# Wider small products, softmax sums spread by DMA, and a new order of steps in a 32-image, four-layer attention kernel

## The chip, the cores and the metric

The kernel runs on one core of one Trainium2 chip. The core has a matrix engine (TensorE, PE in the profile, with its weight loads as PEld), VectorE (DVE), ScalarE (ACT), GpSimd (POOL), and SyncE (SP), which here issues all DMA transfers. The engines run their own instruction lists and meet at semaphores. The metric is the time of one launch over all 32 images, in microseconds (us); less is better.

## The reference

Each image has 128 channels and 1024 pixels. It goes through four layers:

```python
x = _L0_conv_ref(x, ...)   # group norm of 8 groups, attention with one head, projection, + normed input
x = _L1_conv_ref(x, ...)   # group norm of 32 groups, attention with 8 heads of 16 channels, + input
x = _L2_conv_ref(x, ...)   # instance norm, attention with one head, + input
x = _L3_conv_ref(x, ...)   # linear attention
```

Layers 0 and 2 form 1024 x 1024 scores over 128 channels, take a softmax over the keys and multiply with v. Layer 1 does it for eight heads. The core of layer 3 has no softmax:

```python
Qn = _l2_norm(Q).transpose(0, 2, 1)
Kn = _l2_norm(K)
tailor_sum = 1.0 / (N + jnp.einsum('bnc,bc->bn', Qn, Kn.sum(-1) + EPS))
matrix = jnp.einsum('bmn,bcn->bmc', Kn, V)
matrix_sum = V.sum(-1)[:, :, None] + jnp.einsum('bnm,bmc->bcn', Qn, matrix)
return gamma * matrix_sum * tailor_sum[:, None, :]
```

## The kernel before

An image lies in SBUF as 128 partitions (channels) by 1024 elements (pixels), worked on in two halves of 512 pixels or eight tiles of 128. The work of an image is cut into some fifty kinds of steps, each a function of one engine with a few instructions: `f_` steps belong to layers 0 and 2 (the argument `layer` tells which), `p_`, `m_`, `s_` and `o_` to layer 1, `t_` to layer 3. `g_`, `p_` and `i_` also name the three norms.

The order is written out by a table. `TIME` gives each step of an image a number, `PERIOD` is the distance of two images in the same unit. All steps of all images are sorted by `i * PERIOD + TIME`, and `play` has each engine run its own steps in that sequence. The numbers are not waited for: only the sequence that they give counts, and several images are in flight at once. `FIRST` and `FINAL` could shift the first and last three images; both hold zeros.

In the middle TensorE has, per image: scores of layers 0 and 2 (`f_scores`, three passes with split operands into `P_SC`), products with v (`f_pv` into `P_FULL`), maxima of rows (`f_max` and for the heads `m_max`, both into `P_MAX`, read by VectorE in `f_max_read` and `m_max_read`), scores of heads (`s_scores` into `P_HEAD`, read by ScalarE in `s_exp`), products of heads with v (`s_pv` into `P_ACC`), and all smaller products, which share one PSUM tile, `P_CHAIN`. Each step that writes `P_CHAIN` waits until the reader of the step before has left it (`chain_free`, `chain_left`); the readers' sequence comes from the same table.

TensorE runs a matmul in a tile form that its number of rows and columns sets. A product of 128 x 128 uses the full array. Heads' maxima and scores use 63 or 64 rows, products of heads with v 17 columns. `m_turn` turns a group's maxima with 32 columns. In layer 3 `t_matrix` and `t_turn` have 17 columns and `t_ksum` and `t_out` 17 rows. `o_spread` uses 16 rows, `f_spread` 2.

The softmax of layers 0 and 2 ends as follows. GpSimd adds the eight exponentials of a half into `fsum` (`f_add`); `f_sums` on TensorE adds over partitions for both halves at once; `f_row` (ScalarE) copies four rows to `cw`; `f_gather` (DMA) spreads the 1024 sums over 128 partitions; `f_recip` (VectorE) takes reciprocals of 8 elements a partition and splits each in two parts; `f_return` (DMA) brings the two parts back as rows of `zrow`; `f_spread` (TensorE, two products, one for each half) spreads the row over all partitions; `f_divide` (VectorE) multiplies `f_num` by it in PSUM and, in layer 0, adds the residual and writes `x_1`, whose last write frees `x_in` for the load of the next image. In layer 2, `f_out` (GpSimd, line 785) adds the residual, once an image.

## Time and profile before

| | us |
|---|---|
| median of 3 runs | 6110.75 (6108.04 to 6114.91) |
| profiled execution, span | 6119.0 |
| TensorE busy | 5733.8 (94%) |
| VectorE busy | 4583.2 (75%) |
| ScalarE busy | 4154.7 (68%) |
| GpSimd busy | 3432.1 (56%) |

The profiled execution is one launch; its rows add up to its own span, which is 8 us above the median. Busy time of TensorE is what its matmuls cover, with ends that are modelled, so starts are the safer readings. A granted clock of 1.00 is 2.4 GHz, and lower figures for a stretch are a mean of that and 1.2 GHz.

### The profile page before, as it was taken

What the parts mean: (1) busy time and instruction counts of PE and PEld (TensorE: products, weight loads), DVE (VectorE), ACT (ScalarE), POOL (GpSimd) and SP (SyncE); (2) the same over time, 40 slices, a digit from 0 to 9 for tenths busy, and PEclk for the clock granted to TensorE, in tenths of its full rate; (3) what the DMA queues carried; (4) which work ended last, traced back from release to release, by engine and by line L of the source; (5) the groups of instructions that cost most, each with busy time, mean ns of one, the idle gap of its engine ahead of it and who ended that gap; (6) DMA issues with size and microseconds to landing.
All of it is one profiled execution on the core that took longest, in us unless ns stands there. A gap on an engine that the chain in (4) does not pass through costs nothing.

```text
span 6119.0 us, 81671 instructions
## 1 busy us (share of the span) xinstructions
PE 5733.8 (94%) x28818; PEld 2703.8 (44%) x28818; DVE 4583.2 (75%) x5748; ACT 4154.7 (68%) x5764; POOL 3432.1 (56%) x2739
## 2 busy tenths in 40 slices
PE   5789999999999999999999999999999999999885
PEld 2334444444444444444444444444444444444332
DVE  2677777877877778777777787777778777778642
ACT  2367777777777776777777777777777777777652
POOL 4336565556665655665555666555566655556333
PEclk7799999999999999999999999999999999999986
DMA  1011111011101101110101110110111011111100
GB/s 34 7 27 24 25 25 26 21 31 28 31 19 30 27 21 31 28 28 23 26 21 31 28 31 19 31 26 21 31 28 30 20 26 24 28 31 28 23 10 8
DMA packets 103479, 154.22 MB, mean 25 GB/s; under 512 B 63776, under 2 KB 66080, under 8 KB 102944
## 3 DMA queue, kind: packets, MB, share of 16 engines
q1 hardware_dynamic: 103072, 149.00, 10.9%
q8 instruction: 230, 3.77, 0.2%
q14 instruction: 177, 1.45, 0.1%
HBM read 18.13 MB, written 16.78 MB: 6 GB/s over the span
## 4 chain that ended last, share of the span: by engine, by line
PE 76%; DVE 15%; ACT 3%; issue 2%; POOL 1%; DMA 1%; SPq 1%; POOLq 0%; DVEq 0%; ACTq 0%
PE p_chain L1257 17%; PE p_max L1257 16%; PE p_sc L1257 12%; PE p_full L1257 11%; PE p_acc L1257 11%; PE p_head L1257 9%; DVE mx_half L1064 8%; DVE f2mx L1059 3%; ACT p L928 2%; DVE fp L1113 1%; DVE f0mx L1059 1%; ACT exact L835 0%; DVE x L1163 0%; POOL fsum L779 0%; DVE f_num L1131 0%
## 5 line engine op out<-in xcount | busy, mean ns | idle before, releaser
L1064 DVE TENSOR_REDUCE mx_half<-p_max 128x2 f32<-128x1024 f32 x2048 | 2508.6, 1225 | 882.7 <-PE p_max L1257 868.6
L928 ACT ACTIVATE p<-p_head 128x1024 f32<-128x1024 f32 x2048 | 2093.7, 1022 | 1001.0 <-PE p_head L1257 915.0
L758 POOL TENSOR_TENSOR fp_lo<-fp,fp_hi 128x512 fp32r<-128x512 f32 x1024 | 1319.8, 1290 | 866.7 <-ACT fp L892 866.5
L779 POOL TENSOR_TENSOR fsum<-fsum,fp 128x512 f32<-128x512 f32 x768 | 988.2, 1287 | 270.2 <-ACT fp L892 270.0
L1257 PE MATMUL p_acc<-p,v 128*17 128x512 f32 x8192 | 1080.0, 602 | 7.1 <-ACT p L928 7.0
L1257 PE MATMUL p_max<-ks,qs 63*128 63x512 f32 x4096 | 972.0, 471 | 79.5 <-DVE mx_half L1064 57.4
L1257 PE MATMUL p_head<-qs,ks 64*128 64x512 f32 x4096 | 966.0, 467 | 30.4 <-ACT p L928 17.9
L890 ACT ACTIVATE fp_hi<-fp 128x512 fp32r<-128x512 f32 x1024 | 642.8, 628 | 371.9 <-DVE fp L1113 293.6
L1257 PEld LDWEIGHTS p_max<-ks,qs 63*128 63x128 f32 x4096 | 386.8, 186 | 776.1 <-DVE mx_half L1064 614.4
L1257 PEld LDWEIGHTS p_head<-qs,ks 64*128 64x128 f32 x4096 | 385.9, 185 | 749.4 <-issue 412.2
L892 ACT ACTIVATE fp<-fp 128x512 f32<-128x512 f32 x1024 | 632.8, 618 | 0.0
L1059 DVE TENSOR_REDUCE f0mx<-p_max 128x1 f32<-128x1024 f32 x256 | 313.4, 1224 | 176.3 <-PE p_max L1257 176.2
L1113 DVE TENSOR_TENSOR fp<-p_sc,cw 128x512 f32<-128x512 f32 x512 | 349.2, 682 | 71.3 <-POOL fsum L779 30.3
L1059 DVE TENSOR_REDUCE f2mx<-p_max 128x1 f32<-128x1024 f32 x256 | 312.6, 1221 | 103.8 <-PE p_max L1257 103.8
L1113 DVE TENSOR_TENSOR fp<-p_sc,f_shifts 128x512 f32<-128x512 f32 x512 | 349.8, 683 | 53.4 <-PE p_sc L1257 29.3
L775 POOL TENSOR_TENSOR fsum<-fp 128x512 f32<-128x512 f32 x128 | 165.5, 1293 | 333.7 <-ACT fp L892 333.6
L1257 PEld LDWEIGHTS p_acc<-p,v 128*17 128x17 f32 x8192 | 139.0, 95 | 333.3 <-issue 314.5
L1257 PE MATMUL p_sc<-f0q_hi,f0k_hi 128*128 128x512 f32 x512 | 254.4, 497 | 13.3 <-DVE fp L1113 10.2
L1257 PE MATMUL p_sc<-f2q_hi,f2k_hi 128*128 128x512 f32 x512 | 245.8, 480 | 16.4 <-DVE fp L1113 16.2
L1257 PE MATMUL p_full<-fp_hi,f2v_hi 128*128 128x512 f32 x512 | 231.9, 453 | 5.7 <-POOL fp_lo L758 4.5
L1257 PE MATMUL p_full<-fp_hi,f0v_hi 128*128 128x512 f32 x512 | 232.8, 455 | 3.3 <-POOL fp_lo L758 3.3
L1257 PE MATMUL p_max<-f2k_hi,f2q_hi 128*128 128x512 f32 x512 | 189.4, 451 | 35.2 <-DVE f2mx L1059 25.0
(189 smaller groups left out, 8135.5 us busy)
## 6 DMA issues: line engine op xcount, KB each, us to landing
qs<-cq_hi SPq DMA_DIRECT2D x128, 256.0 KB, 4.7
ks<-ck_hi SPq DMA_DIRECT2D x128, 256.0 KB, 4.7
x_in<-x_dram SPq DMA_DIRECT2D x32, 512.0 KB, 3.4
qs<-cq_lo SPq DMA_DIRECT2D x64, 256.0 KB, 4.4
ks<-ck_lo SPq DMA_DIRECT2D x64, 256.0 KB, 5.1
out_dram<-x SPq DMA_DIRECT2D x32, 512.0 KB, 2.9
o<-o SPq DMA_DIRECT2D x256, 32.0 KB, 2.0
zrow<-rz SPq DMA_DIRECT2D x128, 16.0 KB
```

Of the source, the lines that this page charges most:

```text
L758: pool.tensor_tensor(fp_lo[u % 2][:, :], fp[u % 2][:, :], f32(fp_hi[u % 2][:, :]), ALU.subtract).then_inc(f.plo, 1)
L775: pool.tensor_tensor(dst, fp[(u - 1) % 2][:, :], fp[u % 2][:, :], ALU.add)\
L779: pool.tensor_tensor(dst, dst, fp[u % 2][:, :], ALU.add).then_inc(f.sum, 1)
L890: act.activation(fp_hi[u % 2][:, :], fp[u % 2][:, :], ACT.Exp, scale=float(C) ** -0.5).then_inc(f.p, 1)
L892: act.activation(fp[u % 2][:, :], fp[u % 2][:, :], ACT.Exp, scale=float(C) ** -0.5).then_inc(f.pexact, 1)
L928: act.activation(p1[slot][:, 2 * pr:2 * pr + 2, :], P_HEAD[:, :].rearrange("p (e n) -> p e n", e=2), ACT.Exp, scale=float(DH) ** -0.5).the ...
L1059: dve.reduce_max(f_mx[layer][:, v:v + 1], P_MAX[:, :], AX.X).then_inc(sem.max_read, 1)
L1064: dve.reduce_max(mx_half[:, pr, :, t, kh], P_MAX[:, :].rearrange("p (e n) -> p e n", e=2), AX.X)\
L1113: dve.tensor_tensor(fp[u % 2][:, :], P_SC[:, :], f_shifts[u // T][:, :], ALU.add)\
L1257: return pe.matmul(dst, lhsT, rhs, start=start, stop=stop)
```

## The change

There are three parts, and a new table.

First, small products are made wide enough for the full array. `WIDE` is 65. `t_matrix` and `t_turn` take 65 columns of zero-padded or neighbouring operands instead of 17, `t_out` and `t_ksum` 65 rows; the rows beyond 17 of `ma` are multiplied by zero (`first`). `m_turn` takes 65 columns (`mx1` is padded), `o_spread` 128 rows (`spread_r` and `zrow` are zeroed at the start). The sign of the maxima moves from a negative identity matrix to the readers (`m_neg` multiplies by -1, `f_less` subtracts), so the packed weights that are loaded are 1972 columns wide instead of 2356. Heads' maxima, scores and products with v keep their form.

Second, the sums of layers 0 and 2 are spread by DMA. `f_sums` works once per half (four products of 128 columns), `f_recip` takes the reciprocal of the four rows straight from `P_CHAIN`, and `f_return` issues four DMAs per half, each of which writes one row of 128 values to 128 partitions of `fsum` (64 KB). `f_divide` reads `fsum`. `f_row`, `f_gather` and `f_spread` are gone. `f_add` may write the first sum of a half only when the other layer's divide of the same half is through (`f.div`).

Third, steps of the norms that had one name on two engines have now two (`g_var` and `g_root`, and so on), with times of their own. `TIME` is new, `PERIOD` is 179.716 in place of 205.571, and the first three and the last three images have tables of their own (`EARLY`, `LATE`).

The tables are left out of this diff; it has one line of each kind.

```diff
-PERIOD = 205.571
+WIDE = HALF_C + 1
+
+PERIOD = 179.716
...
-FIRST = [0.000, 0.000, 0.000]
-FINAL = [0.000, 0.000, 0.000]
+EARLY = [
+    dict(load=[184.26],
...
-        spread_r = sb("spread_r", [SPREAD, C], F32R)
+        spread_r = sb("spread_r", [C, C], F32R)
+        first = sb("first", [WIDE, 1])
...
-            def f_gather(b, layer):
+            def f_return(b, h, layer):
                 f = full(layer)
-                sp.wait_ge(sem.chain, chain_left("f_row", b, layer))
-                sp.dma_start(f_zt[layer][:, :], sums4[0::32, :]).then_inc(f.zt, 16)
...
+                sp.wait_ge(sem.chain, chain_left("f_recip", b, h, layer))
+                for j in range(4):
+                    part = slice(h * HALF + j * C, h * HALF + (j + 1) * C)
+                    row = f_rz[32 * j:32 * j + 1, h, :].rearrange("a (x n) -> a x n", x=1)
+                    sp.dma_start(fsum[:, part], row.broadcast_to([1, C, C])).then_inc(f.row[h], 16)
...
+                if kt == 1 and layer == 0:
+
+                    after(pool, (sem.f2.div, b.shift(-3), PER.f_div, h + 1),
+                          (sem.f0.div, b.shift(-1), PER.f_div, h + 1))
...
-                act.activation(ma[:, :], P_CHAIN[0:D3 + 1, 0:C + 1], ACT.Copy).then_inc(sem.chain, 1)
+                act.activation(ma[:, :], P_CHAIN[0:WIDE, 0:C + 1], ACT.Copy,
+                               scale=first[:, :]).then_inc(sem.chain, 1)
...
-                dve.tensor_copy(neg[:, g, :], P_CHAIN[0:G1 * T, 0:C]).then_inc(sem.chain, 1)
+                dve.tensor_scalar(neg[:, g, :], P_CHAIN[0:G1 * T, 0:C], -1.0, None, ALU.mult).then_inc(sem.chain, 1)
...
+                dve.reciprocal(f_rz[:, h, :], P_CHAIN[0:97, 0:C]).then_inc(sem.chain, 1)
...
-                dve.tensor_tensor(f_num[:, q], f_num[:, q], P_CHAIN[:, :], ALU.mult)\
-                   .then_inc(sem.chain, 1)
+                dve.tensor_tensor(f_num[:, q], f_num[:, q], fsum[:, q], ALU.mult)\
+                   .then_inc(f.div, 1)
...
-                mm(P_CHAIN[0:G1 * T, 0:C], mx1[:, g, :], mat("neg_ident")).then_inc(sem.m_t, 1)
+                mm(P_CHAIN[0:WIDE, 0:C], mx1[:, g, :], mat("ident")).then_inc(sem.m_t, 1)
...
-                mm(P_CHAIN[:, :], spread_r[:, :], zrow[0:SPREAD, half(h)]).then_inc(sem.o_rb, 1)
+                mm(P_CHAIN[:, :], spread_r[:, :], zrow[:, half(h)]).then_inc(sem.o_rb, 1)
...
                 for j in range(4):
-                    part = slice(j * N // 4, (j + 1) * N // 4)
-                    last = mm(P_CHAIN[32 * j:32 * j + 1, 0:N // 4], ones[:, 0:1], fsum[:, part])
+                    part = slice(h * HALF + j * C, h * HALF + (j + 1) * C)
+                    last = mm(P_CHAIN[32 * j:32 * j + 1, 0:C], f32(ones_r[:, 0:1]), fsum[:, part])
...
-                    last = mm(P_CHAIN[0:D3 + 1, tile(t)], t_dn[:, 4 * h + t, :], mat("ident"))
+                    wide = slice((D3 + 1) * (4 * h + t), (D3 + 1) * (4 * h + t) + WIDE)
+                    last = mm(P_CHAIN[0:WIDE, tile(t)], t_dn_flat[:, wide], mat("ident"))
```

Where work moves is seen in three places of the order. The first is TensorE at the start, image 0 in layer 0: `p_max<-f0k_hi,f0q_hi` are its maxima, two products to a tile; `p_chain<-cw,x_in` make v; `f_diag` is the base of the shift, `p_sc` the scores. Before:

```order
L1257 MATMUL p_chain<-x_in,cw 128x512 x4
L1257 MATMUL p_max<-f0k_hi,f0q_hi 128x512 x2
L1257 MATMUL p_chain<-cw,x_in 128x128 x4
L1257 MATMUL p_max<-f0k_hi,f0q_hi 128x512 x2
L1257 MATMUL p_chain<-cw,x_in 128x128 x4
L1257 MATMUL p_max<-f0k_hi,f0q_hi 128x512 x12
L1257 MATMUL p_chain<-f_diag,ones_r 128x512
L1257 MATMUL p_sc<-f0q_hi,f0k_hi 128x512
```

And with the change:

```order
L1928 MATMUL p_chain<-x_in,cw 128x512 x4
L1928 MATMUL p_max<-f0k_hi,f0q_hi 128x512 x2
L1928 MATMUL p_chain<-cw,x_in 128x128 x4
L1928 MATMUL p_max<-f0k_hi,f0q_hi 128x512 x2
L1928 MATMUL p_chain<-cw,x_in 128x128 x4
L1928 MATMUL p_max<-f0k_hi,f0q_hi 128x512 x2
L1928 MATMUL p_sc<-f0q_hi,f0k_hi 128x512
L1928 MATMUL p_sc<-f0q_lo,f0k_hi 128x512
L1928 MATMUL p_sc<-f0q_hi,f0k_lo 128x512
L1928 MATMUL p_max<-f0k_hi,f0q_hi 128x512 x4
L1928 MATMUL p_chain<-f_diag,ones_r 128x512
```

All eight tiles of maxima stood ahead of the base and the first scores. Now three tiles stand ahead of the first scores and five ahead of the base, the others among the scores.

The second place is SyncE around the load of an image (`x_in<-x_dram`), in the steady part. `fsum<-f_rz` and `zrow<-f0rz` return sums, `out_dram<-x` stores an older image, `qs` and `ks` are operands of the heads. Before:

```order
L632 DMA qs<-neg 2x16x128
L653 DMA zrow<-rz 4x32x32 x2
L659 DMA f0zt<-cw 128x1x8
L668 DMA zrow<-f0rz 1x128x8 x2
L612 DMA x_in<-x_dram 128x1024
L632 DMA qs<-neg 2x16x128
L625 DMA qs<-cq_hi 32x2x1024
L627 DMA ks<-ck_hi 32x2x1024
```

And with the change:

```order
L1338 DMA zrow<-rz 4x32x32 x2
L1317 DMA qs<-neg 2x16x128
L1347 DMA fsum<-f_rz 128x1x128 x4
L1351 DMA out_dram<-x 128x1024
L1297 DMA x_in<-x_dram 128x1024
L1347 DMA fsum<-f_rz 128x1x128 x4
L1310 DMA qs<-cq_hi 32x2x1024
L1312 DMA ks<-ck_hi 32x2x1024
```

The gather (`f0zt<-cw`) and the return of two rows are replaced by two sets of four broadcasts, and the load stands directly behind a store.

The third place is TensorE at the end, the last image from the sums of layer 2 on. Before:

```order
L1257 MATMUL p_chain<-fsum,ones 1x256 x4
L1257 MATMUL p_chain<-zrow,ones_r 128x512 x2
L1257 MATMUL p_chain<-cw,x 128x160 x8
L1257 MATMUL p_chain<-tm,ka 17x129 x8
L1257 MATMUL p_chain<-cw,ma 128x17
L1257 MATMUL p_chain<-cw,t_dn 17x128 x8
L1257 MATMUL p_chain<-tm,ma 128x512 x2
```

And with the change:

```order
L1928 MATMUL p_chain<-fsum,ones_r 1x128 x4
L1928 MATMUL p_chain<-cw,x 128x160 x8
L1928 MATMUL p_chain<-tm,ka 65x129 x8
L1928 MATMUL p_chain<-cw,ma 128x17
L1928 MATMUL p_chain<-cw,t_sq 65x128 x8
L1928 MATMUL p_chain<-tm,ma 128x512 x2
```

The two products that spread the sums are gone, the four that add the second half have 128 columns instead of 256 for both halves, and the products of layer 3 are 65 wide instead of 17.

## Rows read from the trace of the kernel before

**Rows 1.** The page: busy time, share of the span and instructions of each engine.

```profile
PE 5733.8 (94%) x28818; PEld 2703.8 (44%) x28818; DVE 4583.2 (75%) x5748; ACT 4154.7 (68%) x5764; POOL 3432.1 (56%) x2739
```

**Rows 2.** Table of windows: microseconds, busy time per engine, granted clock, DMA share.

```profile
core 0: us, PE busy (x) PEld busy (x) DVE busy (x) ACT busy (x) POOL busy (x), PEclk, DMA share, GB/s
0.00:200.00 200.00, 110.30 (x272) 56.19 (x272) 66.37 (x104) 48.59 (x80) 77.44 (x75) 0.71 0.11 28
200.00:400.00 200.00, 164.35 (x766) 67.52 (x765) 133.69 (x148) 109.35 (x143) 70.83 (x59) 0.91 0.06 12
1600.00:5000.00 3400.00, 3299.19 (x16959) 1563.83 (x16951) 2694.43 (x3374) 2438.89 (x3386) 2006.72 (x1595) 1.00 0.12 26
...
6000.00:6119.00 119.00, 70.15 (x199) 39.49 (x198) 28.59 (x45) 28.50 (x50) 51.02 (x39) 0.66 0.02 9
```

**Rows 3.** Line 785, f_out on GpSimd: whole span, then 1200 to 5500 us.

```profile
L785 POOL TENSOR_TENSOR x<-f_num,x x32: 2337/2392/2402, 548.6 to 6084.6; 128x1024 f32<-128x1024 f32 x32
...
L785 POOL TENSOR_TENSOR x<-f_num,x x24: 2381/2392/2402, 1269.6 to 5422.4; 128x1024 f32<-128x1024 f32 x24
```

**Rows 4.** Timeline of TensorE, steady stretch: start, length, instruction.

```profile
3011.46 0.40 PE L1257 MATMUL p_full<-fp_hi,f2v_lo 128*128 128x512 f32 x1
3011.79 0.50 PE L1257 MATMUL p_max<-ks,qs 63*128 63x512 f32 x2
...
3012.45 0.50 PE L1257 MATMUL p_sc<-f2q_hi,f2k_hi 128*128 128x512 f32 x1
3012.78 0.40 PE L1257 MATMUL p_sc<-f2q_lo,f2k_hi 128*128 128x512 f32 x1
3013.02 0.40 PE L1257 MATMUL p_sc<-f2q_hi,f2k_lo 128*128 128x512 f32 x1
```

**Rows 5.** Timeline of TensorE around one spread of layer 0.

```profile
3071.06 0.50 PE L1257 MATMUL p_chain<-zrow,ones_r 2*128 2x512 f32 x1
3071.49 0.50 PE L1257 MATMUL p_head<-qs,ks 64*128 64x512 f32 x2
```

**Rows 6.** Groups of TensorE by shape: busy, mean ns, idle time ahead.

```profile
L1257 PE MATMUL p_chain<-cw,x_in 128*128 128x128 f32 x512 | 70.2, 282 | 0.7 <-ACT exact L867 0.6
L1257 PE MATMUL p_chain<-cw,t_dn 128*17 128x128 f32 x512 | 68.4, 278 | 2.7 <-DVE t_dn L1215 1.9 <-ACT tm L946 0.8
```

**Rows 7.** Timeline of all engines, close of layer 0 of image 0.

```profile
100.72 0.61 PE L1257 MATMUL p_chain<-fsum,ones 128*1 128x256 f32 x8 [3.34 <-POOL fsum L779]
...
106.97 0.79 PE L1257 MATMUL p_chain<-zrow,ones_r 2*128 2x512 f32 x1 [2.13 <-DMA zrow<-f0rz]
...
111.00 0.35 SPq L612 DMA_DIRECT2D x_in<-x_dram  x1
```

**Rows 8.** Timeline of TensorE, maxima of layer 0 of image 0.

```profile
50.37 1.22 PE L1257 MATMUL p_max<-f0k_hi,f0q_hi 128*128 128x512 f32 x2 [1.31 <-DVE f0mx L1059]
52.91 1.22 PE L1257 MATMUL p_max<-f0k_hi,f0q_hi 128*128 128x512 f32 x2 [1.32 <-DVE f0mx L1059]
```

**Rows 9.** Timeline of TensorE, between image 0's layer 1 and image 1's statistics.

```profile
133.02 2.07 PE L1257 MATMUL p_chain<-cw,hx 128*128 128x128 f32 x8 [0.69 <-ACT v L874]
135.87 0.56 PE L1257 MATMUL p_chain<-g_mv,cw 128*128 128x2 f32 x2 [0.78 <-ACT v L874]
```

**Rows 10.** Groups of VectorE by shape: busy, mean ns, idle time ahead.

```profile
L1064 DVE TENSOR_REDUCE mx_half<-p_max 128x2 f32<-128x1024 f32 x2048 | 2508.6, 1225 | 882.7 <-PE p_max L1257 868.6
...
L1006 DVE BATCH_NORM_STATS2 p_bn<-x 128x6 f32<-128x512 f32 x32 | 21.9, 684 | 0.1
...
L1144 DVE RECIPROCAL rz<-zt 128x32 f32<-128x32 f32 x64 | 21.8, 341 | 16.6 <-DMA zt<-o 16.3
...
L1119 DVE RECIPROCAL f2rz<-f2zt 128x8 f32<-128x8 f32 x32 | 6.2, 193 | 18.2 <-DMA f2zt<-cw 18.2
```

**Rows 11.** DMA issues of the page: count, KB each, us to landing.

```profile
x_in<-x_dram SPq DMA_DIRECT2D x32, 512.0 KB, 3.4
...
o<-o SPq DMA_DIRECT2D x256, 32.0 KB, 2.0
```

## What the change is predicted to do

> **What bounds the kernel now.** I read the busy times first. TensorE is busy 5733.8 of 6119.0 us, 94% [rows 1], and no other engine is near: in the table of windows, over 1600 to 5000 us, VectorE works 2694 of 3400 us, ScalarE 2439, GpSimd 2007, and TensorE 3299.19 at a granted clock of 1.00 [rows 2]. So in the middle an image costs what TensorE has to do for it, plus what it stands idle. The pace is in the row of f_out, the one GpSimd addition per image that closes layer 2: 24 of them between 1269.6 and 5422.4 us, 23 steps in 4152.8 us, or **180.56 us an image** [rows 3]. The window holds 3400 / 180.56 = 18.83 images, and its idle TensorE time is 3400 - 3299.19 = 100.8 us, so **5.35 us an image** stand idle and 175.2 are work.
>
> Then I read the ends. In the first 400 us TensorE is busy 110.30 and 164.35 us, so **125.4 us idle**, and the granted clock is 0.71 and 0.91 of full speed [rows 2]. In the last 119 us it is busy 70.15, **48.9 us idle**, clock 0.66 [rows 2]. There are too few images in flight there to fill the engine: a chain of one image sets the time. That gives three separate sums: 28 steady images, the front, the end.
>
> **The pace: what TensorE has to do.** The change widens the small products of layer 3, the turn of the maxima and the spread of layer 1, so that they run in the full tile form. Two prices decide what that is worth. The first is the wider product itself: four matmuls with 128-wide weights take 282 ns each, four with 17-wide weights 278 [rows 6]. The columns streamed are what is paid for, so widening costs nothing. The second is a change of tile form between neighbours. In the timeline around 3011 us (rows of 128 x 512 products start to start) a full-form product followed by a full-form one takes 0.23 to 0.24 us (3012.78 to 3013.02); the last before a change takes 0.33 (3011.46 to 3011.79), the first after one 0.33 (3012.45 to 3012.78) [rows 4]. So each change costs about 0.2 us, half ahead of it and half behind it.
>
> It is tempting to multiply: 14 small blocks an image are widened or removed (four spreads of layers 0 and 2, two of layer 1, two turns of the maxima, and six blocks of layer 3), each with two changes. But a small block that stands next to another small-form block (the heads' scores and maxima and the products with v, all still narrow) has no full-form neighbour, and a widened block put between them now makes two changes where there were fewer. What counts is the number of neighbours of unlike form in TensorE's order. Counted over the images 8 to 24 it is 177 an image before and 175 after. The widening alone so brings 2 x 0.2 = 0.4 us.
>
> The other part is the end of a softmax in layers 0 and 2. Before, the sums went over ScalarE, a gather, VectorE, a return by DMA, and then two TensorE products per layer that spread one row over 128 partitions. Such a block takes 0.43 us to the next start (3071.06 to 3071.49) [rows 5], of which 0.2 are its two changes. Four an image are removed: 4 x 0.23 = 0.92 us. The sums themselves stream as many columns as before (eight products of 128 for four of 256). Together 0.92 + 0.4 = **1.3 us an image**, and 28 images make **36 us**.
>
> What is added lies on other engines. VectorE now takes the reciprocal of 128 elements a row straight from the sums: 32 elements take 341 ns and 8 take 193 [rows 10], a slope of 6.2 ns an element, so about 0.93 us, four times an image, in place of two short ones with their casts: some 2.6 us more in an engine that idles (3400 - 2694) / 18.83 = 37 us an image [rows 2]. SyncE issues 16 broadcasts of 64 KB an image where there were six small transfers. Each lands between what 32 KB take (2.0 us) and 512 KB take (3.4) [rows 11], nearer to the first: 2.1. In the middle these are off the path as long as the next image's work is queued on TensorE, which 94% says it is. If that cover goes, each layer's close is a wait of the 4.9 us computed below, twice an image.
>
> The bounds of the pace: had the idle 5.35 us gone too, 6.65 us an image; if the new order loses as much as it saves, 0. The idle time is made of waits for VectorE's reads of maxima and for transfers; the order changes them, and the trace of before can't say in which direction. I take neither gain nor loss for it.
>
> The timeline shows a change at some 0.2 us [rows 4], nothing like the length of a product. The Trainium skill, in "TensorEngine Tiling (Array Packing)", Key Properties, says that a change of tiling mode drains TensorE; the trace agrees in kind, at 0.2 us, and a reader who went by the rule alone would count two changes saved for each of the 14 blocks and arrive at the third rival below.
>
> **The front.** Image 0 runs alone. Three steps can be priced. The maxima loop of layer 0 runs at 2.54 us a tile (50.37 to 52.91) [rows 8], and before, all eight tiles came ahead of the first shift and scores; now the first scores follow the third and the shift the fifth: 3 x 2.54 = 7.6 us. The close of layer 0 took from the sums at 100.72 to the spread at 106.97, 6.25 us, and to the load of the next x_in at 111.00, 10.3 us [rows 7]. The new one is 0.5 for the sums, 0.93 reciprocal, up to four issues of 0.35 (the SyncE issue at 111.00 lasted that) and 2.1 landing, 4.9: 1.4 us less. Then the products for v of layer 1, two blocks of 2.85 us on the slow clock (133.02 to 135.87) [rows 9], stood ahead of image 1's first statistics; they now stand behind its q and k: 5.7 us. That is 15 us that I can name, the lower bound. The upper bound is all idle time of the first 400 us, 125. Beyond the named steps, images 0 to 2 have times of their own, so work of image 1 can fall into image 0's gaps. Each of the chain's own waits (maxima, exponentials, DMA round trips) stays, though, so not all of it can be filled. I take half, **60 us**.
>
> **The end.** By the same reasoning the last three images have an order of their own; image 31's close of layer 2 saves the 1.4 us of above, the lower bound; the upper one is the 48.9 us idle of the last stretch. Layer 3 of the last image is a chain with nothing beside it, which no order shortens. I take half, **25 us**.
>
> **The sum.** 36 + 60 + 25 = 121 us less than the profiled span of 6119.0: 5998. The median of the runs, 6110.75, is 8 us below that span, so the time is **5990 us**. With the bounds: 36 + 15 + 1 = 52 gives 6059, and 36 + 125 + 49 = 210 gives 5901.
>
> **The rivals.**
> First, the ends stay as they are: the chain of one image sets them, and an order can't shorten a chain. Only the 36 us remain: 6119 - 36 - 8 = 6075. For it: the first layer's rows are a strict chain, the slow clock stays. Against it: image 1 was held up by steps that did not depend on it. Chance 0.09.
> Second, the idle 5.35 us of the middle go as well: 28 x 6.65 = 186, with the ends 271, so 5840. Against it: the other engines' waits have not become shorter. Chance 0.04.
> Third, every widened block is rid of its two changes: 14 x 0.4 + 0.92 = 6.5 us an image, 28 x 6.5 = 182, with the ends 267, so 5844. The count of 175 speaks against it. Chance 0.03.
> Fourth, **slower**: the load of x_in. Before, in SyncE's order it stood behind the return of layer 0's sums, and VectorE had five reads of layer 2's maxima, six of layer 1's and the statistics of x_1 between the last write of x_1, which frees x_in, and the first statistics of the next image: eleven reads of 1.2 us alone are 13 us. Now the load stands directly behind the store of an older image, which waits for that image's layer 3, and VectorE has only two reads of maxima (1.225 each), two statistics of 0.684 and some small ones, about 5 us, ahead of the statistics that need x_in [rows 10]. The load takes 3.4 us [rows 11]: a cover of 1.4 us or so. If the store's wait ends late, VectorE stands still at the statistics, with the reads of the heads' maxima behind it, and TensorE with them. It decides from 133 / 29 = 4.6 us an image, where it eats the 121 and another 12; at 6 us an image it gives 6119 - 121 + 174 - 8 = 6164. For it: the thin cover. Against it: the store belongs to an image three places older, whose layer 3 waits for TensorE alone. Chance 0.07.
> Fifth, the change does not do what it says for the time: the new order's waits eat the 1.3 us an image and the ends stay, 6111. Chance 0.04.
>
> **How the numbers follow.** The forecast has 0.73. The range reaches from the upper gain of the ends (5901) over the case of the ends that stay (6075), with ten us for its own uncertainty: 5900 to 6085. The other four cases, 0.18, are left out. A difference under 0.2%, 12 us, can't be told from none in a measurement of this kernel. Faster by more than that are forecast, first, second and third rival: 0.89; the fifth is within it: 0.04; slower: 0.07.
>
> **What would show it.** In the changed kernel's trace: the steps of f_out should be 179.3 us apart (181 or more: the fourth or fifth rival; 174: the second or third). TensorE's work an image, by the same window, should be about 174 us, and its idle time still near 5. The first f_out should come at 490 to 535 instead of 548.6, the last one 34 us or less ahead of the end. The widened products should still take 0.28 us. If the statistics of x_in wait for a DMA by more than a microsecond an image, the fourth rival has begun. The prediction is wrong if TensorE's work an image moves by more than 2 us either way, or if the front gives more than the 125 us that were idle.

## The result: 13.5% slower, and where the time went

The changed kernel takes 6940.41 us (median of 4 runs, 6938.90 to 6944.19), the kernel before 6112.82 in the same measurement: a ratio of 1.1354, with a 95% interval of 1.1338 to 1.1370. The forecast was 5990, with a range of 5900 to 6085. It missed in size and in sign.

The busy times of the changed kernel's page, against [rows 1]: TensorE is still the busiest engine, but its share has fallen from 94% to 86%.

```profile
PE 5954.2 (86%) x29202; PEld 2800.9 (40%) x29202; DVE 4760.2 (69%) x5685; ACT 4146.7 (60%) x5700; POOL 3436.9 (50%) x2742
```

The rows of f_out, over the whole span and from 1600 to 5000 us, against [rows 3]:

```profile
L1466 POOL TENSOR_TENSOR x<-f_num,x x32: 2339/2366/2377, 551.9 to 6903.3; 128x1024 f32<-128x1024 f32 x32
...
L1466 POOL TENSOR_TENSOR x<-f_num,x x16: 2363/2366/2377, 1794.1 to 4917.8; 128x1024 f32<-128x1024 f32 x16
```

The first f_out comes at 551.9 us instead of 548.6 and the last at 6903.3 instead of 6084.6; from there to the end it is 34.1 us, as before (34.4). So of the 818.4 us by which the span grew (6937.4 - 6119.0), 815.4 lie between the first and the last image: the pace. In the middle it is (4917.8 - 1794.1) / 15 = **208.25 us an image** against 180.56. The rest of this document is about these 27.7 us; the intervals below are worked out from the same row of each kernel.

The same window, to be read against the third line of [rows 2] (microseconds, busy time of PE, PEld, DVE, ACT and POOL, granted clock, DMA share):

```profile
1600.00:5000.00 3400.00, 2995.03 (x14931) 1416.36 (x14932) 2439.59 (x2902) 2110.44 (x2906) 1750.11 (x1389) 0.94 0.20 28
```

TensorE idles 3400 - 2995.03 = 405 us, 24.8 an image where it was 5.35. It is also *busier* per image, 183.4 us for 175.2, though its work was to shrink: the granted clock is 0.94 instead of 1.00.

The table of waits says for what VectorE stood still (in all, times, longest, in us):

```profile
DVE f_num L1800 <- DMA fsum<-f_rz: 512.6, 98, 10.5
```

That is 512.6 / 32 = 16.0 us an image in front of f_divide. And TensorE's own waits:

```profile
PE p_max L1928 <- DVE mx_half L1733: 398.5, 213, 7.0
PE p_sc L1928 <- DVE fp L1782: 276.5, 78, 6.7
```

One such place in the timeline (start, length, instruction, idle time ahead and what ended it), close of a half of layer 2:

```profile
3404.39 0.95 DVE L1794 RECIPROCAL f_rz<-p_chain 97x128 f32<-97x128 f32 x1
...
3405.37 4.04 SPq L1347 DMA_DIRECT2D fsum<-f_rz  x4
...
3416.33 0.69 DVE L1800 TENSOR_TENSOR f_num<-f_num,fsum 128x512 f32<-128x512 f32 x1 [7.76 <-DMA fsum<-f_rz]
...
3418.21 0.79 PE L1928 MATMUL p_max<-ks,qs 63*128 63x512 f32 x2 [6.91 <-DVE mx_half L1733]
```

The reciprocal is done at 3405.34, SyncE takes 4.04 us for the four issues, and the divide starts at 3416.33: **10.96 us from the first issue**, of which VectorE stood still for 7.76. The next read of maxima comes behind the divide in its order, and TensorE, which waits for that read, loses 6.91 us. Two windows of a twentieth of an image each show the second price, the columns being those of [rows 2]:

```profile
3405.90:3416.30 10.40, 5.40 (x20) 2.53 (x18) 2.33 (x3) 5.13 (x9) 5.07 (x4) 0.96 0.68 60
3416.30:3426.70 10.40, 8.47 (x41) 5.44 (x41) 8.18 (x10) 4.24 (x8) 4.17 (x4) 0.71 0.56 120
```

In the first TensorE works 5.40 of 10.4 us; in the next the granted clock is 0.71, so it spends part of it at 1.2 instead of 2.4 GHz. A stall is paid for again behind it.

### The profile page after: what moved, and what is told of

The parts are those of the page before. It is cut to its first block, busy times and chain, and to the rows that moved or that the text cites. A ratio compares the mean times of both kernels' runs of the same rounds, so it can differ in the third digit from the quotient of the medians.

```text
span 6937.4 us, 82637 instructions
## 1 busy us (share of the span) xinstructions
PE 5954.2 (86%) x29202; PEld 2800.9 (40%) x29202; DVE 4760.2 (69%) x5685; ACT 4146.7 (60%) x5700; POOL 3436.9 (50%) x2742
## 4 chain that ended last, share of the span: by engine, by line
PE 55%; DVE 15%; DMA 14%; SPq 6%; issue 5%; ACT 2%; POOL 1%; DVEq 0%; POOLq 0%; ACTq 0%
PE p_max L1928 13%; DMA fsum<-f_rz 12%; PE p_chain L1928 10%; PE p_sc L1928 9%; PE p_acc L1928 9%; DVE mx_half L1733 8%; PE p_full L1928 8%; PE p_head L1928 6%; SPq L1347 3%; SPq L1312 2%; DMA zt<-o 2%; SPq L1310 2%; DVE f_rz L1794 1%; DVE fp L1782 1%; ACT p L1596 1%
## 5 line engine op out<-in xcount | busy, mean ns | idle before, releaser
L1928 PE MATMUL p_max<-ks,qs 63*128 63x512 f32 x4096 | 1057.1, 512 | 437.9 <-DVE mx_half L1733 397.4
L1928 PE MATMUL p_acc<-p,v 128*17 128x512 f32 x8192 | 1159.6, 640 | 1.9 <-ACT p L1596 1.9
L1928 PE MATMUL p_head<-qs,ks 64*128 64x512 f32 x4096 | 923.7, 446 | 36.1 <-ACT p L1596 31.4
L1800 DVE TENSOR_TENSOR f_num<-f_num,fsum 128x512 f32<-128x512 f32 x128 | 109.8, 858 | 512.6 <-DMA fsum<-f_rz 512.6
L1928 PEld LDWEIGHTS p_sc<-f0q_hi,f0k_hi 128*128 128x128 f32 x512 | 103.8, 203 | 389.4 <-DVE fp L1782 321.9
L1928 PE MATMUL p_full<-fp_hi,f0v_hi 128*128 128x512 f32 x512 | 251.4, 491 | 7.9 <-POOL fp_lo L1439 7.7
```

The costliest lines, as they stand in the source:

```text
L1928: return pe.matmul(dst, lhsT, rhs, start=start, stop=stop)
```

## The experiments

The kernels stand in the order of the argument: what makes the transfer slow, what the slow transfer does, what is left of the new order without it, and the two parts of the change that can be taken alone. The code cuts leave out sizes of tiles and counts of semaphores that follow from them. Kernels that leave out part of the result, and the control with late divides and fast transfers, have one run each; runs of one and the same kernel here lie within 0.3% of each other.

### What makes a broadcast slow

The DMA issues of the changed kernel's page, to be read against [rows 11]:

```profile
fsum<-f_rz SPq DMA_DIRECT2D x512, 64.0 KB, 6.4
```

64 KB land in 6.4 us in the median, where I had put 2.1 between 2.0 for 32 KB and 3.4 for 512 KB. Three kernels tell count of packets, bytes and place apart.

**One row of four.**

```diff
-                for j in range(4):
+                for j in range(1):
                     part = slice(h * HALF + j * C, h * HALF + (j + 1) * C)
```

> The changed kernel with one broadcast per half instead of four: only the first 128 of a half's 512 values are spread, the other three quarters of the divide use the raw sums, so that part of the computation is left out. Theory (the way of the four broadcasts, 10.5 to 10.9 us from the first issue to the divide in the trace of the changed kernel, stands in VectorE's order with only 4 to 9 us of other work ahead of it): the way falls to 3.5 to 5 us, VectorE's wait for fsum from 16 us an image to under 3, the interval of f_out from 208.2 to 180-187 us, the time to 6000-6250. Rival (the new order itself is bad, whatever the transfers do): the interval stays above 200 us, the time above 6700.

Measured: 6272.80 us. The rows of f_out and of the DMA issues:

```profile
L1466 POOL TENSOR_TENSOR x<-f_num,x x18: 2380/2385/2396, 1630.7 to 4821.6; 128x1024 f32<-128x1024 f32 x18
```

```profile
fsum<-f_rz SPq DMA_DIRECT2D x128, 64.0 KB, 4.1
```

The interval is (4821.6 - 1630.7) / 17 = 187.7, a little over the forecast 180 to 187, and the time is over the forecast 6000 to 6250. One row alone lands in 4.1 us. So three quarters of the 27.7 us go with the other three rows, and 7 stay: the transfers are not everything.

**Same packets, 128 partitions.**

```diff
-                    row = f_rz[32 * j:32 * j + 1, h, :].rearrange("a (x n) -> a x n", x=1)
-                    sp.dma_start(fsum[:, part], row.broadcast_to([1, C, C])).then_inc(f.row[h], 16)
+                    sp.dma_start(fsum[:, part], mat("ident")).then_inc(f.row[h], 16)
```

> The changed kernel with the four transfers of a half reading a 128 x 128 tile (the identity) instead of one row 128 times: the same count of transfers, packets (128 of 512 B each) and bytes, but from 128 partitions; the spread of the sums is left out. If the price of the broadcast lies in reading one partition over and over, the way falls to 3.5 to 5 us and the time to 6000-6250. If it lies in the count of packets, the way stays at 10 to 11 us and the time at 6850-7000.

Measured: 6273.86 us, interval (4815.6 - 1631.9) / 17 = 187.3. That is 24 us over the 6000 to 6250 forecast for the price of one partition, for the same 7 us an image, and far from the 6850 to 7000 for the count of packets.

```profile
fsum<-cw SPq DMA_DIRECT2D x512, 64.0 KB, 1.9
```

**Long packets, one partition.**

```diff
-                for j in range(4):
-                    part = slice(h * HALF + j * C, h * HALF + (j + 1) * C)
-                    row = f_rz[32 * j:32 * j + 1, h, :].rearrange("a (x n) -> a x n", x=1)
-                    sp.dma_start(fsum[:, part], row.broadcast_to([1, C, C])).then_inc(f.row[h], 16)
+                row = cw[0:1, 0:HALF].rearrange("a (x n) -> a x n", x=1)
+                sp.dma_start(fsum[:, half(h)], row.broadcast_to([1, C, HALF])).then_inc(f.row[h], 16)
```

> The changed kernel with one broadcast of a row of 512 constants per half: the same 256 KB a half into the same place, still from one partition, but in 128 packets of 2 KB and one issue instead of 512 packets of 512 B and four; the spread of the real sums is left out. If packets are the price, the way falls to 3 to 5 us and the time to 6000-6250. If bytes out of one partition are, it stays at 9 to 11 us and the time above 6800.

Measured: 6948.97 us, interval (4923.9 - 1801.0) / 15 = 208.2, the changed kernel's own.

```profile
fsum<-cw SPq DMA_DIRECT2D x128, 256.0 KB, 11.4
```

The three say the same. As many packets and bytes from 128 partitions land in 1.9 us; a quarter of the packets with the same bytes from one partition change nothing. What costs is bytes out of one partition: 64 KB take 4.1 us and 256 KB 11.4, so 192 KB more take 7.3 us, or 26.9 GB/s. The changed kernel's four rows come to the same. They are issued some 0.6 us apart, but land one behind the other: 4.6, 6.5, 8.7 and 10.8 us after the first issue (medians of 84 halves in the middle of its trace), nearly as late as 256 KB out of one partition. Whether a few neighbouring partitions would be as slow was not tried. The Trainium skill, in "SBUF — State Buffer", The DMA port swizzle, has DMAs reach SBUF through 16 ports, four neighbouring partitions and the four 32 above them behind one, at about 27 GB/s each; the measured slope agrees with one port. By that mapping the four rows, on partitions 0, 32, 64 and 96, lie behind two ports and not four; the rows that land one behind the other show no gain from the second.

**A repair: rows in 32 partitions.**

```diff
-                    last = mm(P_CHAIN[32 * j:32 * j + 1, 0:C], f32(ones_r[:, 0:1]), fsum[:, part])
+                    last = mm(P_CHAIN[32 * j:32 * j + 32, 0:C], f32(ones_r[:, 0:32]), fsum[:, part])
...
-                dve.reciprocal(f_rz[:, h, :], P_CHAIN[0:97, 0:C]).then_inc(sem.chain, 1)
+                dve.reciprocal(f_rz[:, h, :], P_CHAIN[:, 0:C]).then_inc(sem.chain, 1)
...
-                    sp.dma_start(fsum[:, part], row.broadcast_to([1, C, C])).then_inc(f.row[h], 16)
+                    rows = f_rz[32 * j:32 * j + 32, h, :].rearrange("a (x n) -> a x n", x=1)
+                    sp.dma_start(fsum[:, part], rows.broadcast_to([32, 4, C])).then_inc(f.row[h], 16)
```

> The changed kernel with its broadcasts, but each row of sums is made in 32 partitions instead of one (TensorE's ones have 32 columns instead of 1, the reciprocal runs on 128 partitions), and each of the four transfers of a half reads 32 partitions four times instead of one partition 128 times. The full result is computed; counts of transfers, packets and bytes are those of the changed kernel. Theory (reading one partition over and over is the price): from the issue to the divide 3 to 5 us instead of 10.8, interval of f_out 187-189, time 6260-6300, as with the tile of 128 partitions. Rival (that run was fast because its source was a constant that nothing had just written): interval above 200, time above 6700.

Measured: 6277.03 us, 1.0257 (1.0240 to 1.0274) of the kernel before; interval (4823.5 - 1634.8) / 17 = 187.6.

```profile
fsum<-f_rz SPq DMA_DIRECT2D x512, 64.0 KB, 2.2
```

With the full result, from sources just written, the transfer is nearly as fast as from the constant tile (1.9). The last of the four rows lands 4.1 us after the first issue, inside the forecast 3 to 5, and VectorE's wait for fsum falls from 512.6 to 41.6 us. **20.7 of the 27.7 us an image are the reading of one partition.** The windows of the changed kernel and of this one, from the first issue of a half on (the last two columns are the mean busy share of the 16 DMA engines and GB/s), show that the DMA engines did not lack work:

```profile
3405.37:3409.40 4.03, 4.03 (x17) 2.10 (x15) 2.86 (x3) 3.02 (x6) 1.34 (x2) 1.00 0.49 19
```

```profile
3021.80:3027.00 5.20, 5.09 (x24) 1.83 (x23) 4.73 (x8) 3.19 (x5) 0.14 (x1) 1.00 0.23 50
```

Out of one partition they are busy 0.49 of the time for 19 GB/s, out of 32 only 0.23 for 50: the same packets take longer (512 B in these windows 226 ns in the median, and 27).

### What the slow transfer does

**Divides later in the order.** The edit is in the tables alone, and moves what follows the divides as well; of the template:

```diff
-    f_divide=[175.69, 604.116, 178.206, 638.801],
-    f_out=[639.565],
+    f_divide=[175.69, 612.783, 180.923, 645.394],
+    f_out=[646.158],
```

> The changed kernel with its four broadcasts, but the divides moved back in the tables so that 11.5 to 12.5 units lie between the return and the divide (before 3.8 to 8.8), and what follows them (f_out and the start of layer 3, the statistics of layer 1, the load and statistics of the next image) by as much. Nothing is computed otherwise. Theory (an uncovered wait in VectorE's order): VectorE's wait for fsum falls from 16 us an image to under 4, the interval of f_out from 208.2 to 181-190, the time to 6050-6350. Rival (the order as a whole or the load of the transfers on other transfers): the interval stays above 200, the time above 6700.

Measured: 6521.27 us, 1.0663 (1.0646 to 1.0681); interval (4820.4 - 1712.3) / 16 = 194.3, at neither forecast. From the table of waits:

```profile
DVE rz L1556 <- DMA zt<-o: 281.5, 63, 20.8
...
PE p_head L1671 <- DMA qs<-neg: 119.3, 30, 6.2
DVE f_num L1543 <- DMA fsum<-f_rz: 53.4, 26, 10.5
```

The wait for fsum is nearly gone (53.4 us where it was 512.6), and 14 us an image with it. In its place VectorE waits 281.5 us for the gather of the heads' sums, and TensorE 119.3 us for the heads' shifts (`qs<-neg`).

**The same with fast transfers**, as a control (the edits of the last two).

> The run with the late divides, its sums made in 32 partitions and its transfers reading 32 partitions four times, as in the run with 32 rows; the full result is computed. A control: with late divides and the slow broadcasts the interval was 194, with the old places and the fast broadcasts 187.6. Theory (with the late divides what is left is the other transfers, those of the heads' sums and shifts, which stand behind the slow broadcasts in SyncE's queue): with fast ones the interval is 187-188.5, the time 6260-6310. Rival (moving the divides costs by itself): 192-195, 6420-6530.

Measured: 6382.50 us, interval (4908.1 - 1666.1) / 17 = 190.7, between theory and rival.

```profile
DVE rz L1556 <- DMA zt<-o: 124.4, 63, 20.8
...
PE p_head L1671 <- DMA qs<-neg: 27.4, 30, 1.5
```

So the later places cost some 3.1 us by themselves (190.7 against 187.6), and the slow broadcasts, even with the divides out of their way, another 3.6 (194.3 against 190.7). When the broadcasts are fast, the wait for the gather falls from 281.5 to 124.4 us, and TensorE's wait for the shifts from 119.3 to 27.4, which is 2.9 us an image. That is a slow transfer delaying others of the same queue. Most of the 20.7 us is the uncovered wait, a smaller part the queue.

**Spread by TensorE instead** (the rows in 32 partitions again; `f_return`, now a step of TensorE, stands in the template just ahead of the divide, 2.6 to 35 units later than in the changed kernel).

```diff
+            def f_return(b, h, layer):
+                f = full(layer)
+                pe.wait_ge(sem.chain, chain_left("f_recip", b, h, layer))
+                chain_free("f_divide", b, h, layer)
+                for j in range(4):
+                    pick = mat("ident")[:, 32 * j:32 * j + 1].broadcast_to([C, C])
+                    last = mm(P_CHAIN[:, tile(j)], pick, f_rz[:, h, :])
+                last.then_inc(f.row[h], 1)
```

> The changed kernel with the broadcasts taken out of the transfers: the sums are made in 32 rows each, the reciprocal is taken on 128 partitions, and TensorE spreads the four rows with four full-form products of 128 columns just ahead of the divide, into the shared PSUM tile. Everything else, tables included, is the changed kernel's; the full result is computed. Four such blocks add about 4 x 0.8 = 3.3 us an image to TensorE. Theory (the broadcasts cost 20 us an image in two ways, uncovered waits and other transfers behind them, and the new order by itself is some 7 us an image worse than the one before): interval of f_out 187-192 us, time 6270-6420. Rival (the new order is good once nothing comes late): interval 180-184, time 6030-6160.

Measured: 6452.37 us, 1.0548 (1.0532 to 1.0564); interval (4969.4 - 1671.9) / 17 = 194.0, above the theory's 187 to 192. Sixteen full products an image cost 6.4 us more than the fast transfers, where I had counted 3.3 for the products alone; whether the rest is the turn in the PSUM tile that they share with other steps was not tried. Spreading by DMA was not wrong as such.

### What is left of the new order

With fast transfers the new order is still 187.6 - 180.6 = 7.0 us an image slower than the one before. In the waits of VectorE of the kernel with 32 rows the gather of the heads' sums stands out (16.3 us in the kernel before, [rows 10]):

```profile
DVE rz L1813 <- DMA zt<-o: 121.4, 63, 27.3
```

**No wait for the gather** (on the kernel with the wide source; so that nothing is overwritten, SyncE waits for the gather before it moves the heads' rows, and VectorE waits for it in the divide of layer 1, which stands later).

```diff
+                sp.wait_ge(sem.o_z, b.at(PER.o_z, 16))
...
-                dve.wait_ge(sem.o_z, b.at(PER.o_z, (g + 1) * 16))
-                dve.reciprocal(rz[:, g, :], zt[:, g, :]).then_inc(sem.o_dve, 1)
+                dve.reciprocal(rz[:, g, :], f32(ones_r[:, 0:32])).then_inc(sem.o_dve, 1)
...
+                dve.wait_ge(sem.o_z, b.at(PER.o_z, 32))
```

> The run with the wide source (no spread of the sums), and in layer 1 the reciprocal of the heads' sums reads ones instead of the gathered sums, so that VectorE no longer waits for that gather (its transfer is still issued); so the sums of layers 0, 1 and 2 are left out of the result. In the middle of that run VectorE waited 3.6 us an image there, since the new order leaves the gather 2 to 3 units and puts it behind six loads of 256 KB. Theory (too little slack for round trips is what makes the new order slower than the one before): the interval falls from 187.7 to 184-186, the time to 6160-6240. Rival (VectorE would wait elsewhere): above 187, above 6255.

Measured: 6182.78 us, interval (4931.9 - 1613.4) / 18 = 184.4: 2.9 us an image, inside the theory's range.

**And a short reciprocal.**

```diff
-                dve.reciprocal(f_rz[:, h, :], P_CHAIN[0:97, 0:C]).then_inc(sem.chain, 1)
+                dve.reciprocal(f_rz[:, h, 0:8], P_CHAIN[0:97, 0:8]).then_inc(sem.chain, 1)
```

> As the run without the wait for the gather, and the reciprocal of the sums of layers 0 and 2 takes 8 elements a row instead of 128, 4 x 0.76 = 3.0 us an image less for VectorE. Theory (there are stretches in which VectorE is over 95% busy and TensorE waits for it): the interval falls by another 1 to 3 us, to 182-184, the time by 30 to 95. Rival (VectorE idles 37 us an image and takes it in): the same as that run within 10 us.

Measured: 6180.89 us, 1.9 less, which single runs can't tell from nothing and which is far from the 30 of the theory. The reciprocals, 0.95 us each, are hidden.

**The gather's reader later** (on the kernel with 32 rows; of the template, and the same in the other tables).

```diff
-    o_recip=[432.903, 515.135],
-    o_return=[433.733, 515.965],
+    o_recip=[440.903, 516.635],
+    o_return=[441.733, 517.465],
```

> The run with 32 rows, with the reciprocal and the return of the heads' sums 8 units later in the tables for the first group of heads and 1.5 later for the second, and nothing else; the full result is computed. Theory (VectorE's wait for the gather, 3.6 us an image, goes where there is room): interval 184.5-186.5, time 6190-6250, still slower than the kernel before, since some 4 us an image are the order's own. Rival (the wait moves to TensorE's spread of layer 1): 187-188, above 6260.

Measured: 6159.30 us, 1.0071 (1.0054 to 1.0088); interval (4905.4 - 1602.7) / 18 = 183.5, a microsecond better than the forecast range. 2.9 us an image over the kernel before are left. Its timeline shows one of three places where TensorE idles over a microsecond in every image:

```profile
2537.08 1.27 POOL L1203 TENSOR_TENSOR fsum<-fsum,fp 128x512 f32<-128x512 f32 x1
2537.12 1.38 DVE L1603 TENSOR_TENSOR ka<-tm,t_rn 128x128 f32<-128x128 f32 x1
...
2538.31 1.34 POOL L1182 TENSOR_TENSOR fp_lo<-fp,fp_hi 128x512 fp32r<-128x512 f32 x1
2538.43 1.38 DVE L1606 TENSOR_TENSOR qa<-tm,t_rn 128x128 f32<-128x128 f32 x1
...
2539.73 1.21 DVE L1476 TENSOR_REDUCE mx_half<-p_max 128x2 f32<-128x1024 f32 x1
...
2541.00 0.50 PE L1671 MATMUL p_max<-ks,qs 63*128 63x512 f32 x2 [1.24 <-DVE mx_half L1476]
```

The scalings of keys (ka) and queries (qa), small products of two SBUF operands, take 1.38 us each while GpSimd works on fp_lo and fsum next to them; the read of maxima comes behind them, and TensorE waits 1.24 us. The second place lies behind the low part of the heads' reciprocal (`rz<-rz`), the third behind `mx`, the fold of the heads' maxima. The groups of VectorE (busy us, mean ns) of this kernel, and then those of the kernel before:

```profile
L1561 DVE TENSOR_TENSOR rz<-rz 128x32 fp32r<-128x32 f32 x64 | 70.8, 1106 | 2.2
...
L1603 DVE TENSOR_TENSOR ka<-tm,t_rn 128x128 f32<-128x128 f32 x32 | 41.2, 1288 | 6.1 <-POOL t_rn L1214 6.1
L1606 DVE TENSOR_TENSOR qa<-tm,t_rn 128x128 f32<-128x128 f32 x32 | 40.7, 1272 | 0.0
```

```profile
L1191 DVE TENSOR_TENSOR ka<-tm,t_rn 128x128 f32<-128x128 f32 x32 | 33.5, 1047 | 6.1 <-POOL t_rn L790 6.1
...
L1149 DVE TENSOR_TENSOR rz<-rz 128x32 fp32r<-128x32 f32 x64 | 16.4, 257 | 2.2
...
L1194 DVE TENSOR_TENSOR qa<-tm,t_rn 128x128 f32<-128x128 f32 x32 | 8.9, 279 | 0.0
```

The same instruction takes 279 ns (qa before) or 1272, and 257 or 1106 (the low part of the heads' reciprocal). Before, a mean of 279 ns left no room for such a wait at qa; ka was slow there too (1047). One by one it is either or: of the 32 qa of this kernel 29 begin while a GpSimd instruction runs and take 1.37 us, to 0.15 us behind its end (medians), and the other 3 take 0.28. Of the 64 low parts of the reciprocal 4 begin beside a running GpSimd instruction in the kernel before, 29 in the changed kernel and 59 here: about half of those here came with the later places of this run. The Trainium skill, in "SBUF — State Buffer", Who interferes with whom, has VectorE's second SBUF operand come through a port that it shares with GpSimd, and whoever comes second wait for the other's whole instruction. The trace agrees: where it is held, qa ends 0.15 us after a GpSimd instruction of 1.27 to 1.34 us, and takes a microsecond more.

**Those three to GpSimd itself.** In the tables the scalings also stand 2.9 units earlier than they did on VectorE, and the return of the heads' sums 0.9 to 1.2 later.

```diff
-                dve.tensor_tensor(rz2[:, g, 1, :], rz[:, g, :], f32(rz2[:, g, 0, :]),
-                                  ALU.subtract).then_inc(sem.o_r, 1)
+            def o_low(b, g):
+                pool.wait_ge(sem.o_dve, b.at(PER.o_dve, 2 * g + 2))
+                pool.tensor_tensor(rz2[:, g, 1, :], rz[:, g, :], f32(rz2[:, g, 0, :]),
+                                   ALU.subtract).then_inc(sem.o_r, 1)
...
-                dve.tensor_tensor(ka[:, :, 0:D3], tm[:, :, D3:2 * D3],
+                pool.tensor_tensor(ka[:, :, 0:D3], tm[:, :, D3:2 * D3],
...
-                dve.tensor_tensor(qa[:, :, 0:D3], tm[:, :, 0:D3],
+                pool.tensor_tensor(qa[:, :, 0:D3], tm[:, :, 0:D3],
```

> The run with 32 rows and the later reciprocal of the heads' sums, with three small VectorE products of two SBUF operands per image moved to GpSimd: the two scalings of layer 3's keys and queries, 128 x 128 (1.27 to 1.39 us each where GpSimd was busy, 0.28 to 0.29 where not), and, once per group of heads, the low part of the reciprocal, 128 x 32 (1.0 to 1.2 us against 0.19). The full result is computed. In the middle of the trace TensorE is idle 1.26, 1.21 and 1.09 us an image right behind these, waiting for reads of maxima that stand behind them in VectorE's order. Theory (VectorE's two-operand instructions wait while GpSimd works, and the new order puts these three where that delays TensorE): interval from 183.5 to 180-181.5 us, time 6050-6110, so as fast as the kernel before or faster. Rival (the reads would be late anyway, VectorE's work is what counts, or GpSimd becomes late): 183-185, 6140-6200.

Measured: **6090.40 us, 0.9957 (0.9944 to 0.9971) of the kernel before**: 0.4% faster than it, and inside the forecast. The rows of f_out from 1600 to 5000 us, and of GpSimd's groups:

```profile
L1217 POOL TENSOR_TENSOR x<-f_num,x x18: 2377/2386/2392, 1771.3 to 4852.9; 128x1024 f32<-128x1024 f32 x18
```

```profile
L1222 POOL TENSOR_TENSOR rz<-rz 128x32 fp32r<-128x32 f32 x64 | 16.0, 251 | 80.9 <-DVE rz L1582 80.7
L1236 POOL TENSOR_TENSOR qa<-tm,t_rn 128x128 f32<-128x128 f32 x32 | 13.1, 410 | 0.0
L1233 POOL TENSOR_TENSOR ka<-tm,t_rn 128x128 f32<-128x128 f32 x32 | 13.1, 409 | 2.5
```

The interval is (4852.9 - 1771.3) / 17 = 181.3; on GpSimd the three take 251 to 410 ns. In its trace the first two of the three places, 1.26 and 1.21 us an image, are gone, which is about the 2.2 us that the interval fell. The move also takes (70.8 + 41.2 + 40.7) / 32 = 4.8 us an image of work off VectorE and shifts two steps; the run does not tell these from an end of the waiting, which is the larger part of those 4.8. The third place is still there. TensorE's turn of the maxima, from 1600 to 5000 us (busy, mean ns, idle time ahead), here and in the kernel before:

```profile
L1681 PE MATMUL p_chain<-cw,mx 128*65 128x128 f32 x74 | 15.1, 285 | 18.8 <-DVE mx L1508 18.8
```

```profile
L1257 PE MATMUL p_chain<-cw,mx 128*32 128x128 f32 x74 | 14.5, 277 | 8.6 <-DVE mx L1073 6.7
```

It waits 1.0 us an image for `mx`, another VectorE product of two SBUF operands, where it waited 0.4. The 0.6 us between them would be most of the last 0.7 over 180.56; that they are its cause was not tried.

### Two parts taken alone

**The widening, in the order of the kernel before.**

```diff
-                mm(P_CHAIN[0:G1 * T, 0:C], mx1[:, g, :], mat("neg_ident")).then_inc(sem.m_t, 1)
+                mm(P_CHAIN[0:WIDE, 0:C], mx1[:, g, :], mat("neg_ident")).then_inc(sem.m_t, 1)
...
-                    last = mm(P_CHAIN[0:D3 + 1, tile(t)], t_dn[:, 4 * h + t, :], mat("ident"))
+                    wide = slice((D3 + 1) * (4 * h + t), (D3 + 1) * (4 * h + t) + WIDE)
+                    last = mm(P_CHAIN[0:WIDE, tile(t)], t_dn_flat[:, wide], mat("ident"))
```

> The kernel before, in its own order and with its own spread, with the widening of layer 3 and of the turn of the maxima alone (o_spread stays as it was); the full result is computed. In its order the changes of tile form fall from 177 to 175 an image. Theory (what counts is the number of changes, 0.2 us each, and width costs nothing): 0.4 us an image, 12 us in all, 6085-6115, within the measurement of no change. Rival (each widened block saves two changes): 4 us an image, 5980-6000.

Measured: 6122.46 us, 1.0010 (1.0001 to 1.0019), where the kernel before took 6115.98 in the same measurement; the forecast of 6085 to 6115 was missed by 7 us. The four microseconds an image of two changes saved for every block are not there; nor is the gain of 0.4 (the interval is (4884.6 - 1631.5) / 18 = 180.73).

**The ends' tables taken away** (on the kernel with TensorE's spread).

```diff
-EARLY = [
-    dict(load=[184.26],
...
+EARLY, LATE = [], []
```

> The kernel of the run with TensorE's spread, with the own tables of the first and last three images taken away, so that all 32 use the one template; the full result is computed. Theory (the ends' tables are worth what the trace of the changed kernel with short transfers shows, a first f_out 40 us earlier and a drain 25 us shorter than in the kernel before): 60 to 150 us more than with the ends, the interval of f_out the same. Rival (ends are a chain that no order shortens): within 20 us of it.

Measured: 6517.86 us, 65.5 more than with them. The rows of f_out over the whole span, with the tables and without:

```profile
L1201 POOL TENSOR_TENSOR x<-f_num,x x32: 2339/2378/2390, 510.8 to 6422.6; 128x1024 f32<-128x1024 f32 x32
```

```profile
L723 POOL TENSOR_TENSOR x<-f_num,x x32: 2338/2378/2390, 545.4 to 6480.9; 128x1024 f32<-128x1024 f32 x32
```

The first f_out comes 34.6 us later without. From the start of the last four on it is 6457.4 - 5936.7 = 520.7 us with the tables and 6515.7 - 5969.6 = 546.1 without, 25.4 more. So an order of their own shortens both ends of this kernel, if only by part of what stands idle.

## Why the prediction was wrong, step by step

**What bounds the kernel.** TensorE, and the pace of 180.56 us with 5.35 us of idle time: these readings held. In the repaired and faster kernel its work an image is 3263.64 / 18.76 = 174.0 us, from this window:

```profile
1600.00:5000.00 3400.00, 3263.64 (x17089) 1554.81 (x17087) 2715.46 (x3250) 2413.64 (x3341) 2027.78 (x1669) 1.00 0.14 32
```

The forecast was "about 174", but by two terms of which one was not seen and the other was not isolated (next paragraph), so that this agreement is partly luck.

**The widening.** Width cost next to nothing, as said: in the run of the widening alone TensorE's work an image is 3299.93 / 18.81 = 175.4 us, against 175.2. The 0.4 us for two changes fewer were not seen; the third rival (two changes saved per block) fell with the run of the widening alone. The spread's own 0.92 us was not isolated; the 1.2 us that TensorE's work fell in the end is widening, spread and order together.

**The step that failed** is the transfer: "Each lands between what 32 KB take (2.0 us) and 512 KB take (3.4), nearer to the first: 2.1", and with the issues 3.5 us. I bounded the price by bytes, with rows whose transfers read many partitions (`o<-o` 16, `x_in` DRAM and 128 rows of SBUF). No row that I used showed a read of one partition, so these were not bounds. The page of the kernel before even has a row against a price by bytes, 256 KB from 64 partitions of SBUF into 32, slower than 512 KB (six of these are issued in a row, so they may also wait for one another):

```profile
qs<-cq_hi SPq DMA_DIRECT2D x128, 256.0 KB, 4.7
```

What I priced at 3.5 us took 10.96, from the first issue to the divide. The issues, put at 0.35 us each, were too cheap as well: four took 4.04 us, and 2.58 with 32 rows, where the whole way to the last landing is 4.1 us. So 3.5 would have been near for a source of 32 partitions; what failed is the transfer out of one.

**The step that made it costly** is the cover: "In the middle these are off the path as long as the next image's work is queued on TensorE". The work that counts was VectorE's, which plays its steps in order. I named the cover and the case that it goes, but did not count how far behind the return the divide stands: in the tables 3.8 units in one place, 4.9 in another, 8.8 in a third. The fourth divide stands 36.1 units behind. Three of the four waits an image were open, against a way of 10.96 us, not "twice an image 4.9".

**The reciprocal** was forecast at 0.93 us and hidden; it takes 0.95 and is hidden (1.9 us in all).

**The order.** I took "neither gain nor loss" for it. Without the slow transfers it lost 7.0 us an image: 4.1 by a gather with too little slack (187.6 to 183.5), 2.2 that went with three VectorE instructions held up beside GpSimd (183.5 to 181.3), 0.7 left. This sign was within the bounds that I gave the pace, but its size was not: the lower bound was a loss of what had been saved. And the bounds of the sum, 5901 and 6059, both keep the 36 us of the pace, so neither has a pace that gets worse.

**The front and the end.** In the changed kernel the front gave nothing (551.9 against 548.6): images 0 to 2 pay the same slow closes. With 32 rows and the same tables it comes at 509.6. In the repaired and faster kernel the first f_out is at 502.2, 46.4 us earlier, against a forecast of 60. For the end, the last four f_out of the kernel before and of the repaired one:

```profile
L785 POOL TENSOR_TENSOR x<-f_num,x x4: 2337/2352/2402, 5602.6 to 6084.6; 128x1024 f32<-128x1024 f32 x4
```

```profile
L1217 POOL TENSOR_TENSOR x<-f_num,x x4: 2337/2360/2382, 5578.0 to 6059.8; 128x1024 f32<-128x1024 f32 x4
```

From the first of these to the end of the span it is 6119.0 - 5602.6 = 516.4 and 6094.1 - 5578.0 = 516.1 us: 0.3 us, where I had taken 25 over a lower bound of 1. The tables of the last images are worth 25 us, as the run without them shows for the kernel with TensorE's spread, but the kernel before ends as fast as the repaired one without any. So it is no gain over the kernel before, and half of an idle time was no estimate of one; why the new order needs such tables is open.

**The rivals.** The slower one had the right kind (a transfer whose cover is thin, VectorE in order, TensorE behind it) at the wrong place: the statistics of x_in waited for no transfer at all. The place was one that I had just priced and called covered.

## What to carry to other kernels

A transfer's price is not in its bytes alone: ask from how many partitions it reads, and if no row of the trace reads so few, say that there is no bound. Where engines play their steps in a fixed order, cover is not an engine's idle share but the steps that stand between the start of a transfer and its reader on the reader's engine; count them at each place. A new order moves small instructions next to others that share a port with them, so compare the mean time of the same instruction in both traces before looking at waits.

## What was not expected of the hardware

Reading one partition over and over for a broadcast went at 26.9 GB/s, taken between 64 KB in packets of 512 B and 256 KB in packets of 2 KB, while the same 64 KB from 32 partitions landed in 2.2 us instead of 6.4. A stall of TensorE of some 5 us was followed by a stretch at a granted clock of 0.71, and in the middle of the run 24.8 us of idle time an image came with 8 to 9 us of longer work at a mean of 0.94. And a VectorE product of two SBUF operands of 0.28 us took 1.37 when a GpSimd instruction was already running.
